# Bilinear weights in a PSUM bank of their own; a row's last half chunk transposed through the other chunks' bank

### What is the reference?

```python
def forward(x, off_w, off_b, dw_w, dw_b, pw_w, pw_b):         # the layer that the change acts in
    for g in range(2):                                        # two groups of 32 channels
        xi = x[..., g * Cg:(g + 1) * Cg]
        offsets = conv_same(xi, off_w[g], off_b[g]).reshape(B, H, W, 9, 2)
        loc = clip(grid + kernel_grid + offsets, 0, 127)      # 9 points per pixel
        # x0, y0 = floor(loc); x1, y1 = the next pixel, clipped; four corner weights:
        wa = (x1 - x) * (y1 - y); wb = (x1 - x) * (y - y0)
        wc = (x - x0) * (y1 - y); wd = (x - x0) * (y - y0)
        sampled = wa * xi[y0, x0] + wb * xi[y1, x0] + wc * xi[y0, x1] + wd * xi[y1, x1]
        s = sampled.reshape(B, H, W, 9 * 32)
        s = conv_same(s, dw_w[g], dw_b[g], groups=9 * 32)     # 3x3 depthwise
        s = conv_same(s, pw_w[g], pw_b[g])                    # 1x1, 288 -> 32
    return concatenate(outs, axis=-1)

# x is (4, 128, 128, 64) float32
x = x + conv3x3_then_matmul(group_norm(x))
x = x + forward(group_norm(x), ...)
x = x + focal_modulation(group_norm(x), ...)   # three depthwise convs with gelu, gates, layer norm
x = x + triangle_product(group_norm(x), ...)   # layer norm, gates, product over one axis, layer norm
```

### Which lines change?

The weights `wt`, which VectorE multiplies the gathered entries by, are held in a PSUM bank instead of in SBUF. That bank was the one that received the transposed last half chunk. The half chunk is now transposed into the first quarter of `pt`, after ScalarE has copied the four full chunks out of it; so a row's transposes, ScalarE's copies and TensorE's products each come in two parts, with semaphores between them. Some semaphores of the set-up were merged; of that only a part is shown.

```diff
@@ -231,7 +231,6 @@
         idxn = sb("idxn", [P, ROWS, GK], U32)
         idx = sb("idx", [P, ROWS, GK], U32)
         wtn = sb("wtn", [P, ROWS, GK, 4])
-        wt = sb("wt", [P, ROWS, GK, 4])
         gat = [sb(f"gat{r}", [P, GK, ENTRY]) for r in range(ROWS)]
         srow = [sb(f"srow{i}", [P, KC]) for i in range(2)]
         stt = [sb(f"stt{i}", [P, MCH, PADW]) for i in range(2)]
@@ -283,16 +282,16 @@
 
         PB = [ctx.enter_context(nc.psum_tensor(f"stage{i}", [P, 512], F32)) for i in range(4)]
         pt = ctx.enter_context(nc.psum_tensor("pt", [P, 4, W], F32))
-        ptl_ = ctx.enter_context(nc.psum_tensor("ptl", [P, 4, W], F32))
-        ptl = ptl_[0:C, 0:2, :]
+        wtb = ctx.enter_context(nc.psum_tensor("wtb", [P, 512], F32))
+        wt = wtb[:, 0:ROWS * GK * 4].rearrange("p (r k q) -> p r k q", r=ROWS, q=4)
         acc = [ctx.enter_context(nc.psum_tensor(f"acc{i}", [P, 512], F32)) for i in range(2)]
 
-        banks = [a[:] for a in (*PB, *acc)] + [a[:].rearrange("p a w -> p (a w)") for a in (pt, ptl_)]
-
-
-        loaded, zeroed, composed, biases, wk_ready = sems("loaded", "zeroed", "composed", "biases", "wk_ready")
+        banks = [a[:] for a in (*PB, *acc)] + [pt[:].rearrange("p a w -> p (a w)"), wtb[:]]
+
+
+        loaded, composed, wk_ready = sems("loaded", "composed", "wk_ready")
         (xb_in,) = sems("xb_in")
-        N_LOAD = 11
+        N_LOAD, N_ZERO = 11, 4
         with nc.Block() as block:
             @block.sync
             def _(sp):
...
@@ -857,10 +857,12 @@
                     for r in range(ROWS):
                         yield 3 * r + 2
                         v = n * ROWS + r
+                        act.wait_ge(turned_full, v + 1)
+                        act.wait_ge(rows_used, v + 1)
+                        nc.scalar.activation(stt[r % 2][:, 0:4, 1:W + 1], pt[:], ACT.Copy).then_inc(full_ready, 1)
+                        yield 3 * r + 3
                         act.wait_ge(turned, v + 3)
-                        act.wait_ge(rows_used, v + 1)
-                        nc.scalar.activation(stt[r % 2][:, 0:4, 1:W + 1], pt[:], ACT.Copy)
-                        nc.scalar.activation(stt[r % 2][0:C, 4, 1:W + 1], ptl[:, r % 2, :], ACT.Copy)\
+                        nc.scalar.activation(stt[r % 2][0:C, 4, 1:W + 1], pt[0:C, 0, :], ACT.Copy)\
                             .then_inc(st_ready, 1)
 
                 act.sem_inc(so_s, 2)
...
@@ -1071,16 +1073,20 @@
 
 
 
-                def turn(v, r):
+                def turn_full(v, r):
 
                     pe.wait_ge(summed, v + ROWS + 1)
-                    for m in range(4):
-                        nc.tensor.transpose(pt[:, m, :], srow[r % 2][:, m * P:(m + 1) * P], M["ident"])
-                    nc.tensor.transpose(ptl[:, r % 2, :], srow[r % 2][:, 4 * P:KC], M["ident"]).then_inc(turned, 1)
-
-                def products(a, block_at, s, start=False):
-                    for m in range(MCH):
-                        kk = P if m < 4 else C
+                    for m in range(MCH - 1):
+                        ins = nc.tensor.transpose(pt[:, m, :], srow[r % 2][:, m * P:(m + 1) * P], M["ident"])
+                    ins.then_inc(turned_full, 1)
+
+                def turn_rest(r):
+                    nc.tensor.transpose(pt[0:C, 0, :], srow[r % 2][:, (MCH - 1) * P:KC], M["ident"])\
+                        .then_inc(turned, 1)
+
+                def products(a, block_at, s, chunks, start=False):
+                    for m in chunks:
+                        kk = P if m < MCH - 1 else C
                         for dx in range(3):
                             ins = nc.tensor.matmul(acc[a][:, 0:W], wk[0:kk, m, dx, block_at * C:block_at * C + P],
                                                    stt[s][0:kk, m, dx:dx + W], start=start and m == 0 and dx == 0,
@@ -1093,29 +1099,39 @@
 
                 def step(n, b, i):
                     first = isinstance(i, int) and i == 0
+                    full, rest = range(MCH - 1), (MCH - 1,)
                     for r in range(ROWS):
                         v = n * ROWS + r
                         own, other = r // 2, 1 - r // 2
                         yield 3 * r + 2
-                        turn(v, r)
+                        turn_full(v, r)
                         yield 3 * r + 3
-                        pe.wait_ge(st_ready, v + 1)
+                        pe.wait_ge(full_ready, v + 1)
                         if r % 2 == 0:
-
-                            last = nothing(other) if first and r == 0 else products(other, 0, r % 2)
+                            opening = first and r == 0
+                            if not opening:
+                                products(other, 0, r % 2, full)
+                            turn_rest(r)
+                            products(own, 2, r % 2, full, start=opening)
+                            yield 3 * r + 4
+                            pe.wait_ge(st_ready, v + 1)
+                            last = nothing(other) if opening else products(other, 0, r % 2, rest)
                             last.then_inc(pair_done, 1)
-                            yield 3 * r + 4
-                            products(own, 2, r % 2, start=first and r == 0).then_inc(rows_used, 1)
+                            products(own, 2, r % 2, rest).then_inc(rows_used, 1)
                         else:
-                            products(own, 1, r % 2)
+                            products(own, 1, r % 2, full)
+                            turn_rest(r)
                             yield 3 * r + 4
                             pe.wait_ge(pair_added, 2 * n + own + 2)
-                            products(other, 3, r % 2, start=True).then_inc(rows_used, 1)
+                            products(other, 3, r % 2, full, start=True)
+                            pe.wait_ge(st_ready, v + 1)
+                            products(own, 1, r % 2, rest)
+                            products(other, 3, r % 2, rest).then_inc(rows_used, 1)
                     if isinstance(n, int) and n == STEPS - 1:
                         nothing(1).then_inc(pair_done, 1)
 
                 def start():
-                    pe.wait_ge(wk_ready, MCH * K9)
+                    pe.wait_ge(wk_ready, N_ZERO + MCH * K9)
                     nothing(1, start=True)
 
                 credited = (gate_p, q_p, m_p, m_var_p, t_cen_p, t_var_p, prod, c_cen_p, c_var_p)
```

More of the change, by code:

```diff
@@ L308, in _ @@
                 for t in (wk, zero, stt[0], stt[1]):
-                    nc.gpsimd.memset(t[:], 0.0).then_inc(zeroed, 1)
-                pool.wait_ge(zeroed, 4)
+                    nc.gpsimd.memset(t[:], 0.0).then_inc(wk_ready, 1)
+                pool.wait_ge(wk_ready, N_ZERO)
             @block.vector
@@ L318, in _ @@
                 nc.vector.tensor_copy(cw0[:, 8:12, :], PB[1][:, 0:256])
-                dve.wait_ge(biases, 1)
+                dve.wait_ge(composed, 2)
                 nc.vector.tensor_copy(b0, PB[2][:, 0:1])
@@ L342, in _ @@
                                           stop=(m == MCH - 1))
-                mm.then_inc(biases, 1)
+                mm.then_inc(composed, 1)
         (met,) = sems("met")
@@ L362, in build @@
             "weighted", "summed", "turned", "st_ready", "rows_used", "pair_done", "pair_added", "xr_in", "x2_out")
+        turned_full, full_ready = sems("turned_full", "full_ready")
         padded_c, entries_zeroed = sems("padded_c", "entries_zeroed")
@@ L441, in _ @@
                                 .then_inc(wk_ready, 1)
-                pool.wait_ge(wk_ready, MCH * K9)
+                pool.wait_ge(wk_ready, N_ZERO + MCH * K9)
                 def step(n, b):
```

### What does the profiler show before the change?

The page is one execution under the profiler, slowest core; times in us unless marked ns, Lnnn a source line. Parts: engine busy times, 40 slices in busy tenths (PEclk is TensorE's granted clock), DMA queues, the critical chain, the costliest instruction groups (busy, mean ns, idle before and its releaser), DMA issues.

```text
span 13375.1 us, 136898 instructions
## 1 busy us (share of the span) xinstructions
PE 8114.2 (61%) x46082; PEld 6501.7 (49%) x46082; DVE 4255.4 (32%) x6850; ACT 1677.8 (13%) x3045; POOL 9661.0 (72%) x9269
## 2 busy tenths in 40 slices
PE   5666667666467765554457665654456675655487
PEld 3444445444456644444346654444446654444473
DVE  3233333333233332232233333232233333233233
ACT  1001101011010112110010011210000011210015
POOL 2777777777777777777777777777777777777700
PEclk7787778777678777776678777777678787777688
DMA  3333434334233422332233422332224422332164
GB/s 103 92 84 102 115 83 120 103 91 117 66 118 132 136 61 72 102 92 57 59 98 132 158 62 66 93 102 66 53 74 134 159 86 59 85 109 76 50 239 127
DMA packets 1033598, 1315.00 MB, mean 98 GB/s; under 512 B 186529, under 2 KB 831329, under 8 KB 1015969
## 3 DMA queue, kind: packets, MB, share of 16 engines
q0 software_dynamic: 294912, 604.57, 17.3%
q1 hardware_dynamic: 661664, 657.15, 15.0%
q10 hardware_dynamic: 76800, 50.34, 1.2%
HBM read 1082.07 MB, written 292.16 MB: 103 GB/s over the span
## 4 chain that ended last, share of the span: by engine, by line
POOL 71%; issue 22%; PE 3%; DMA 1%; DVE 1%; ACT 0%; SPq 0%; POOLq 0%; DVEq 0%; ACTq 0%; PEld 0%; PEldq 0%
POOL gat L451 71%; PE stage L982 2%; PE stage L885 1%; DMA table<-room 0%; PE acc L885 0%; DMA room<-b_d 0%; POOLq L449 0%; PE pt L885 0%; PE ptl L885 0%; PE stage L937 0%; POOLq L447 0%; POOLq L457 0%; DMA room<-x 0%; ACT room L776 0%; PE acc L1085 0%
## 5 line engine op out<-in xcount | busy, mean ns | idle before, releaser
L451 POOL DMA_INDIRECT gat<-table,idx x9216 | 9636.5, 1046 | 3010.1 <-issue 2804.4
L1085 PE MATMUL acc<-stt,wk 128*128 128x128 f32 (+1 forms) x30600 | 4502.0, 311 | 315.6 <-ACT stt L863 315.6
L1085 PEld LDWEIGHTS acc<-stt,wk 128*128 128x128 f32 (+1 forms) x30600 | 4259.1, 221 | 744.1 <-ACT stt L863 445.2
L1078 PE MATMUL pt<-mat,srow 128*128 128x128 f32 x2048 | 524.3, 405 | 3993.4 <-DVE srow L1418 3992.8
L1078 PEld LDWEIGHTS pt<-mat,srow 128*128 128x128 f32 x2048 | 342.4, 203 | 4193.4 <-DVE srow L1418 4167.2
L1382 DVE COPY idx<-idxn 128x18 uint32<-128x18 uint32 x512 | 98.1, 192 | 7115.7 <-DMA gat<-table,idx 7107.6
L885 PE MATMUL stage<-room,mat 128*128 128x512 f32 (+1 forms) x1696 | 1037.3, 745 | 574.2 <-DVE room L1291 124.4
L1406 DVE TENSOR_TENSOR gat<-gat,wt 128x2304 f32<-128x2304 f32 x512 | 1309.0, 2557 | 76.5 <-DMA gat<-table,idx 75.8
L862 ACT ACTIVATE stt<-pt 128x512 f32<-128x512 f32 x512 | 305.6, 597 | 7527.7 <-PE ptl L1079 7399.5
L982 PE MATMUL stage<-room 128*128 128x128 f32 x7680 | 892.4, 278 | 20.8 <-DMA room<-toep 18.7
L982 PEld LDWEIGHTS stage<-room 128*128 128x128 f32 x7680 | 877.2, 194 | 31.0 <-issue 22.3
(11 more groups left out here) (180 smaller groups left out, 4031.3 us busy)
## 6 DMA issues: line engine op xcount, KB each, us to landing
gat<-table,idx POOLq DMA_INDIRECT x9216
room<-toep SPq DMA_DIRECT2D x64, 1792.0 KB, 18.4
room<-toep SPq DMA_DIRECT2D x64, 1280.0 KB, 11.3
table<-room SPq DMA_DIRECT2D x128, 512.0 KB
room<-toep SPq DMA_DIRECT2D x64, 768.0 KB, 5.0
toep<-in_taps SPq DMA_DIRECT2D x128, 224.0 KB
toep<-in_taps SPq DMA_DIRECT2D x128, 160.0 KB
room<-in_x SPq DMA_DIRECT2D x4, 4096.0 KB, 15.2
```

What stands on the lines that cost most here:

```text
L451: nc.gpsimd.indirect_dma_start(gat[r][:, k, :], None, table[b][0:NENT * ENTRY].rearrange("(n e) -> n e", e=ENTRY), bass.IndirectOffsetOnAx ...
L1078: nc.tensor.transpose(pt[:, m, :], srow[r % 2][:, m * P:(m + 1) * P], M["ident"])
L1085: ins = nc.tensor.matmul(acc[a][:, 0:W], wk[0:kk, m, dx, block_at * C:block_at * C + P], stt[s][0:kk, m, dx:dx + W], start=start and m == ...
```

### How fast was the old version?

| | |
|---|---|
| time, median of 3 runs | 13376.6 us (13376.52 to 13379.08) |
| span of the profiled execution | 13375.1 us |
| GpSimd (POOL) busy | 9661.0 us, 72% |
| TensorE busy | 8114.2 us, 61% |
| VectorE busy | 4255.4 us, 32% |
| ScalarE busy | 1677.8 us, 13% |
| chain of waits, by engine | POOL 71%, issue 22%, PE 3%, DMA 1%, DVE 1% |
| first and last multiply by `wt` start at | 267.0 us, 12689.2 us |
| VectorE's multiply by `wt`, line 1406 | 512 times, 2557 ns each |
| VectorE's first addition, line 1411 | 512 times, 1351 ns each |
| VectorE's second addition, line 1418 | 512 times, 759 ns each |
| TensorE idle before the transposes, line 1078 | 3993.4 us, released by `srow` |
| VectorE with one operand in PSUM (`stage`), 128x512, line 1332 | 683 ns (median) |
| VectorE with both operands in SBUF, 128x512, line 1277 | 686 ns (mean) |

### Faster or slower?

New time over old: 0.9516, so faster.

The kernel takes 12729.6 us after the change (median of 4 runs, 12727.38 to 12731.55) against 13377.0 us before (median of 4 runs), measured beside it: a ratio of 0.9516, 95% interval 0.9503 to 0.953. The profiled execution has a span of 12725.6 us, 649.5 us less than the 13375.1 us of before.

A forecast was written before the change was run, and what follows sets the result against it. GpSimd's gathers and issue gaps, 93% of the chain of waits, were taken to pace the rows. Removing 1.8 us per row of stretching, less 0.55 still caught, nets 1.25 us, 640 us: 12740 us, range 12630 to 12900.

The forecast's parts named there:

- The main cause: In the rows, weights in PSUM stop VectorE's multiply from holding up GpSimd's gathers; net 1.25 us per row, 640 us.
- The multiply keeps its length: VectorE's multiply by the weights: its length should stay, since PSUM and SBUF operands cost 683 and 686 ns for 128x512.
- What the multiply and the first addition cost before: Gathers stretched under these two VectorE operations before the change: on average near 1.8 us per row, about 920 us.
- What the first addition still costs: After the change the first addition still catches one gather per row, costing 0.4 to 1.0 us, about 0.55.
- The extra hand-over on TensorE and ScalarE is off the path: One more hand-over per row amid the products costs nothing; TensorE has about 7.5 us idle per row of 25 us.
- The way to the other side: Depthwise stage: split transposes and copies exceed TensorE's and ScalarE's slack and pace the rows, about 13450 us; slower given 0.03.
- Rivals for the gain: Follow-up rivals, no chance given: the split makes the gain (about 12730 us without the move); own bank or split needed (12800 or more).

### Why was the prediction right?

The forecast was 12740 us (12630 to 12900), and 12729.6 us was measured. Point by point:

- **The main cause.** GpSimd's gathers pace the rows, and a gather that starts while VectorE runs an operation with both operands in SBUF does not get on until that operation has ended. With its weights in PSUM, VectorE's multiply of 2.55 us per row no longer holds one. The number that shows it: with the weights alone put back into SBUF and all else of the change kept, the kernel took 13371.7 us, the mean gather 1045 ns; with them in PSUM, 12729.6 us and 975 ns. GpSimd's busy time with the gathers fell by 648.7 us and the span by 649.5 us. The Trainium skill's page "SBUF — State Buffer" gives this rule under "Who interferes with whom": a VectorE instruction with two SBUF inputs contends with a GpSimd instruction that reads SBUF, and one with a single SBUF input does not, outside the two-port modes. The traces agree for the gathers, which read their indices from SBUF: 2.24 us for a gather under the multiply before, 0.95 us after.
- **The multiply keeps its length.** Said from 683 and 686 ns for 128x512 with and without a PSUM operand; measured 2551 ns after and 2557 before, for 128x2304. It held, so nothing of the gain is arithmetic done faster.
- **What the multiply and the first addition cost before.** The forecast put them at 1.8 us per row, 920 us, from rows of a few stretches. With neither holding a gather (the first addition, too, reading one operand from PSUM, its right halves left out) the gathers took 8775.7 us; with the weights in SBUF they took 9634.4. The two operations together therefore cost 859 us, 1.68 us per row: the term was 0.12 us too large. The trace of before has nearly the same, and parts it: gathers that started under the multiply were longer than the plain 944 ns by 729 us in all, 1.42 us per row, and those under the first addition by 135 us, 0.26 us per row. The forecast had 1.3 to 2.0 us for the multiply, about 1.55 in its mean, and 0.25 us for the addition; so the multiply's part was read too large. Its figure of 950 us for all stretching is not in the sum; the profile of before gives (1046 - 944) ns x 9216 = 940 us.
- **What the first addition still costs.** The forecast put it at 0.55 us per row, 280 us, from where gathers stand against it. With its right halves replaced by an operand in PSUM the gathers took 212 us less, 0.41 us per row. This term was too large as well, by 0.14 us, and as it is subtracted the two errors cancelled: the net was forecast at 1.25 us per row and measured at (9634.4 - 8987.8) / 512 = 1.26 us. That the point forecast came within 11 us is luck in that part; each of the two terms was off by some 60 to 70 us. That the addition costs more after the change than before is as forecast: before, it caught a gather whose start the multiply's hold had fixed, and stretched the gathers under it by 0.26 us per row; after, by 0.45 us.
- **The extra hand-over on TensorE and ScalarE is off the path.** With the split products, transposes and copies kept and the weights in SBUF, the ratio to the kernel before was 0.9999 (0.9989 to 1.0008). ScalarE waits 2383 us in all for the late half chunk, 4.7 us per row, and the trace shows no engine that waits for the copy behind it. TensorE's idle time ahead of the transposes fell only from 3993.4 to 3698.5 us, so the slack that the forecast counted on is still there.
- **The way to the other side**, that the split transposes and copies would set the pace in the depthwise stage, did not come. In the window there (3600 to 4550 us after the change) TensorE was busy 675 of 950 us, 71%, where 69% of the busiest window was read before.
- **Rivals for the gain.** That products which start before the half chunk is there made it is ruled out by the kernel that keeps the split and has the weights in SBUF: 13371.7 us, no gain. That a bank free of other engines made it is ruled out by the kernel before with the weights moved into the half chunk's PSUM bank, and no split: 12747.1 us, 97% of the gain.

### What carries over to other kernels?

Where the indirect DMAs that GpSimd issues pace a kernel, look in the timeline for its instructions that take longer than their median and at what VectorE runs beside them; an operation with two SBUF operands can cost time on the path though its engine is busy only 32% of the span; here the multiply of 2.56 us cost 1.42 us per row. Putting one operand into PSUM, even a small broadcast one, took that cost away without making the operation faster. The cost is counted per gather held: it starts under the operation and ends 0.82 us after it instead of 0.94 us after its own start. Two such operations close together, as here the multiply and the addition, have to be counted with the gather's phase, because taking one away changes what the other costs. It is shown here for elementwise float32 operations on two tensors against indirect DMAs issued by GpSimd.

### What did the runs show that had not been expected?

- The interference is one-sided. In the kernel before, 487 of the 512 multiplies started while a gather was under way; they took 2544 to 2576 ns, and the 25 others 2550 to 2615 ns, so a gather under way does not hold the multiply. Nor does the multiply hold that gather: none of the 487 took more than 0.96 us, though some had started only 0.01 us ahead of it. One such case, with the next gather, which starts under the multiply and is held:

```profile
4583.26 0.94 POOL L451 DMA_INDIRECT gat<-table,idx  x1 [0.30 <-issue]
4583.38 2.54 DVE L1406 TENSOR_TENSOR gat<-gat,wt 128x2304 f32<-128x2304 f32 x1
4584.51 2.24 POOL L451 DMA_INDIRECT gat<-table,idx  x1 [0.30 <-issue]
```

- So a gather appears to be vulnerable only at its start. An exception stays open: 12 gathers that had started 0.02 to 0.03 us ahead of the first addition, under the copy of the weights, were held by it.
- The Trainium skill's page "SBUF — State Buffer" says under "SBUF: two separate sides" that whichever of the two instructions starts first gets the shared ports for its whole length, and that the other one blocks. The trace agrees for a gather that starts under the multiply (2.24 us), and not for a multiply that starts under a gather (2555 ns on the mean, against 2584 ns of the 25 that do not); the measurement decides.
- The time from the end of VectorE's operation to the end of the held gather is 0.81 to 0.84 us for all 1010 gathers that the multiply and the first addition hold in the kernel before, whichever operation it was.
- The stretching is not the multiply's and the addition's alone. Before, gathers were longer than the plain 944 ns by 937 us in all, and 73 us of that lie outside these two operations, mostly with gathers that start under VectorE operations of the other layers.
- GpSimd's idle time, 0.30 us between gathers, was the same in all five profiles (3008.5 to 3010.1 us in total): a hold lengthens the instruction in the records and not the gap ahead of it, so it doesn't show as a wait and the chain of waits puts it down to GpSimd itself.
